# Two of the second half's four experts, and its gate logits, move from the last head's turn into the first, with expert weights in buffers of their own and new issue orders

### Which function is being tuned?

```python
xn = _layernorm(x)                               # per core: 1024 tokens x 128
# attention: 8 heads, gated delta rule over the tokens
for h in heads:
    S = S * exp(g_t); delta = b_t * (v_t - k_t @ S)
    S = S + outer(k_t, delta); o_t = q_t @ S
s = (rmsnorm(o) * o_norm_w * sigmoid(gate)) @ Wo.T
# feed-forward: every token through all 4 experts, one result kept
logits = xn @ Wg + bg;  idx = argmax(softmax(logits))
h = gelu(xn @ W1[e] + b1[e])                     # 128 -> 512
y = h @ W2[e] + b2[e]                            # 512 -> 128
g = silu(y[idx]);  out = x + s * g
```

### What does the change do?

The expert weights get buffers of their own for the whole kernel, and the second load, with the waits for it, goes. The units of the second half are taken in the order of experts 2, 3, 0, 1. The eight units of experts 2 and 3, the four logits and the comparisons go into the first turn, which gets orders of its own (FIRST); eight units stay in LAST. A buffer `keep` holds two of the comparisons until the end. The orders of FILL, TURN and LAST are all new; TURN has no H step any more.

```diff
@@ -71,10 +71,12 @@
 E1, F1 = 4, 4
 CHOICES = 8
 GROUPS = T // HALF
-EARLY_EXPERTS = E1
-EARLY_UNITS = EARLY_EXPERTS * F1
-
-NARROW_UNITS = EARLY_UNITS + 2 * F1
+UNITS = GROUPS * E1 * F1
+
+ORDER = tuple((0, n) for n in range(E1)) + ((1, 2), (1, 3), (1, 0), (1, 1))
+
+FILL_UNITS, FIRST_UNITS = E1 * F1, (E1 + 2) * F1
+NARROW_UNITS = FIRST_UNITS + F1
 
@@ -129,37 +131,46 @@
 
 
 TURN = {
-    "pe": """L1a -C0d -C0s L1b -C1r +Pa -C1d Va H0b -C1s -C2r X1 -C2d L2a -C2s -C3r +Pk G1 -C3d L2b L3a -C3s -C4r
-        -C4d H1c -C4s L3b -C5r X2 -C5d Vb -C5s +Pq -C6r L4a -C6d G2 -C6s L4b -C7r L5a -C7d X3 Pg -Oa
-        -Ob G3 +Pv L5b X4 L6a H4a G4 L6b -Na X5 -Nb G5 +M0 +L0a +M2 +L0b -Wa -Wb X6 Ka Kb G6 +M4""".split(),
-    "act": """-C0d Sv e3 L1 -C1d +Ba +Ue -C2d +Ul X1 -C3d H +Pk Va -C4d L2 +F h4 -C5d L3 +Sk X2 Vb -C6d +Pq L4
-        -C7d +Z X3 Pg -Oa +Sq e5 -Ob +Pv L5 X4 +Q L6a L6b -Na X5 -Nb h6 X6 Ka Kb G6""".split(),
-    "dve": """-C0s -C1r G0 Y0 L0 -C1s -C2r L1 -C2s -C3r +E -C3s G1 -C4r +T01 -C4s +T02 -C5r +T03 L2 Y1 -C5s -C6r
-        L3 -C6s G2 -C7r +T11 Y2 +T12 +T13 L4 +D G3 +Sq Y3 +T21 L5 +T22 G4 +T23 Y4 L6a L6b +Dq -Ra
-        -Rb G5 -Wa Y5 -Wb +M3 Eg +M4 Eq""".split(),
-    "pool": """L1a L1b L2a L2b L3a L3b L4a L4b L5a -Oa -Ob L5b L6a L6b +L0a +L0b +J""".split(),
+    "pe": """L1a -C0d -C0s L1b -C1r +Pa -C1d -C1s -C2r L2a -C2d Va -C2s -C3r +Pk -C3d -C3s X1 L2b G1 -C4r -C4d L3a
+        -C4s Vb -C5r X2 -C5d L3b -C5s +Pq -C6r G2 -C6d L4a -C6s X3 -C7r L4b -C7d L5a Pg -Oa -Ob +Pv G3 L5b X4
+        -Na L6a L6b G4 X5 -Nb G5 +M0 +L0a +M2 -Wa X6 +L0b -Wb G6 Ka Kb +M4""".split(),
+    "act": """-C0d Sv e3 H L1 -C1d +Ba +Ue -C2d +Ul -C3d +Pk X1 L2 Va -C4d +F X2 -C5d L3 h4 Vb -C6d +Sk +Pq -C7d L4 Pg
+        +Sq X3 -Oa +Pv L5 -Ob X4 e5 +Z L6a L6b -Na X5 -Nb X6 +Q h6 G6 Ka Kb""".split(),
+    "dve": """-C0s -C1r G0 L0 -C1s L1 -C2r Y0 -C2s -C3r +E -C3s G1 -C4r +T01 -C4s +T02 -C5r +T03 Y1 -C5s L2 -C6r G2
+        -C6s L3 -C7r +T11 L4 +T12 +T13 +Sq Y2 +D G3 +T21 L5 +T22 Y3 +T23 G4 Y4 L6a L6b -Ra +Dq -Rb G5 Y5 +M3 -Wa
+        -Wb Eg +M4 Eq""".split(),
+    "pool": """L1a L1b L2a L2b L3a L3b L4a L4b L5a -Oa L5b -Ob L6a L6b +L0a +L0b +J""".split(),
 }
 FILL = {
-    "pe": """Pa u0 b u1 l0 u2 Pk d0 u3 d1 u4 l1 u5 u6 d2 u7 l2 j5c Pq d3 d4 u8 d5 u9 d6 d7 d8 u10 u11 d9 u12 Pv
-        d10 u13 d11 l3 u14 d12 u15 d13 d14 j14c d15 M0 x L0a H0u M2 L0b M4""".split(),
-    "act": """Ba Ue b Ul v0 v1 v2 m0 Pk v3 v4 e0 m1 F v5 v6 v7 Pq v8 w0 v9 h1 Sk m2 Sq v10 Z v11 Pv w1 Q v12 v13
-        v14 m3 v15 h2 w2 w3 x""".split(),
-    "dve": """E T01 T02 T03 T11 T12 T13 Sq D Dq T21 T22 T23 s0 b x M3 M4""".split(),
-    "pool": """L0a L0b J x""".split(),
+    "pe": """u0 u1 Pa u2 b u3 d0 Pk u4 u5 d1 l0 d2 u6 d3 u7 Pq u8 u9 d4 d5 l1 u10 l2 d6 d7 Pv u11 l3 u12 d8 d9 d10
+        u13 u14 d11 u15 M0 M2 d12 d13 d14 d15 M4 L0a j14c x L0b""".split(),
+    "act": """v0 v1 Ba v2 v3 b Ue Pk v4 v5 e0 Ul v6 m0 Pq w0 v7 v8 v9 m1 F m2 Sk Sq Pv h2 v10 Z v11 w1 v12 v13 v14 m3
+        v15 Q w2 w3 h1 x""".split(),
+    "dve": """T01 T02 T03 E T11 T12 T13 D Dq T21 Sq T22 T23 b s0 M3 s1 x M4""".split(),
+    "pool": """L0a L0b J""".split(),
+}
+FIRST = {
+    "pe": """l4 L1a +Pa Va +Pk L1b l5 X1 l6 l7 L2a L2b Vb G1 u16 L3a X2 L3b u17 L4a u18 L4b G2 u19 d16 +Pq d17 u20 X3
+        L5a u21 d18 d19 L5b G3 +Pv X4 u22 G4 L6a L6b u23 d20 d21 X5 d22 d23 G5 +L0a +M0 +M2 Pg +L0b X6 Ka G6 Kb
+        +M4""".split(),
+    "act": """Sv h6 e3 +Ba H +Ue m4 +Ul L1 m5 +Pk m6 Va X1 m7 +F L2 v16 X2 v17 Vb v18 v19 L3 +Pq v20 X3 +Sk +Z v21 L4
+        w4 L5 X4 v22 +Pv L6a +Sq L6b v23 +Q X5 h4 w5 Pg X6 x1 Ka G6 Kb""".split(),
+    "dve": """G0 Y0 L0 +E L1 +T01 G1 L2 +T02 Y1 +T03 G2 Y2 L3 s2 +T11 +T12 +T13 +D G3 L4 Y3 L5 G4 +T21 +T22 L6a +T23
+        +Sq Y4 L6b +Dq Eq s3 G5 +M3 Y5 Eg +M4""".split(),
+    "pool": """L1a L1b L2a L2b L3a L3b L4a L4b L5a L5b L6a L6b +L0a x +L0b +J""".split(),
 }
 LAST = {
-    "pe": """-C0d H0a -C0s -C1r L1a L1b -C1d -C1s H0b -C2r -C2d X1 H1a -C2s L2a -C3r H1b -C3d H1c -C3s L2b L3a
-        -C4r G1 -C4d Va L3b -C4s X2 -C5r L4a -C5d G2 -C5s L4b -C6r Vb -C6d X3 -C6s L5a z0 L5b -C7r G3 -C7d u16
-        Pg -Oa X4 -Ob G4 -Na u17 d16 -Nb u18 X5 L6a L6b u19 d17 G5 -Wa d18 u20 X6 -Wb Ka u21 Kb d19 u22 G6 d20
-        C0d d21 C0s z1 u23 C1r u24 C1d l4 C1s u25 C2r d22 C2d d23 C2s u26 C3r d24 C3d l5 C3s u27 l6 C4r u28 C4d
-        d25 C4s u29 C5r u30 Oa C5d d26 C5s d27 C6r d28 C6d u31 l7 C6s d29 Sa C7r Na d30 C7d d31 Sb Ob Ia Nb Wa
+    "pe": """-C0d L1a -C0s L1b -C1r -C1d Va -C1s u24 -C2r -C2d X1 -C2s L2a -C3r -C3d L2b -C3s G1 -C4r -C4d L3a -C4s
+        L3b -C5r X2 -C5d L4a -C5s G2 -C6r L4b -C6d X3 -C6s Vb G3 -C7r L5a L5b -C7d X4 Pg -Oa -Ob G4 -Na L6a L6b
+        -Nb X5 -Wa G5 Ka u25 -Wb X6 Kb u26 G6 u27 C0d d24 C0s d25 C1r C1d u28 C1s d26 C2r C2d z0 C2s u29 C3r z1
+        u30 C3d Sa C3s Oa C4r u31 C4d d27 C4s d28 C5r C5d d29 C5s d30 C6r C6d Na C6s Sb C7r C7d d31 Ob Ia Nb Wa
         Ib Wb""".split(),
-    "act": """-C0d L1 -C1d -C2d X1 H h7 -C3d L2 Sv -C4d Va y0 X2 L3 -C5d -C6d Vb X3 L4 -C7d Pg -Oa X4 z0 v16 -Ob
-        L5 z1 v17 e8 -Na v18 L6a X5 v19 e9 L6b -Nb v20 Ka v21 X6 Kb w4 G6 v22 C0d v23 C1d v24 C2d v25 w5 m4 v26
-        C3d m5 v27 m6 C4d C5d v28 Oa v29 C6d v30 v31 m7 e10 w6 Na C7d w7 Ob Nb h11 y1""".split(),
-    "dve": """-C0s -C1r G0 -C1s Y0 -C2r L0 -C2s -C3r L1 -C3s -C4r G1 -C4s L2 Y1 -C5r L3 -C5s G2 -C6r Y2 -C6s L4
-        -C7r G3 Y3 G4 Y4 L5 -Ra L6a G5 -Rb Y5 -Wa Eg -Wb L6b Eq C0s C1r C1s C2r C2s C3r C3s C4r C4s C5r C5s C6r
-        z1 ra C6s C7r s1 Ra s2 rb Rb Wa Wb""".split(),
+    "act": """-C0d Sv L1 h11 -C1d H -C2d X1 -C3d Va -C4d L2 v24 X2 -C5d L3 y0 L4 h7 -C6d X3 Vb L5 -C7d X4 Pg -Oa e10
+        -Ob -Na L6a L6b -Nb X5 v25 Ka X6 Kb z0 v26 G6 C0d C1d v27 v28 C2d v29 C3d Oa C4d v30 v31 C5d e8 w6 C6d
+        C7d Na Ob w7 Nb y1""".split(),
+    "dve": """-C0s -C1r G0 -C1s Y0 -C2r L0 -C2s -C3r -C3s L1 -C4r G1 -C4s L2 -C5r Y1 -C5s L3 -C6r G2 L4 Y2 -C6s -C7r
+        G3 Y3 L5 G4 -Ra Y4 -Wa -Rb G5 Y5 L6a Eg -Wb L6b C0s Eq C1r C1s C2r C2s C3r C3s C4r ra C4s C5r C5s C6r
+        C6s C7r Ra rb s4 Rb Wa Wb""".split(),
     "pool": """L1a L1b L2a L2b L3a L3b L4a L4b L5a L5b -Oa -Ob L6a L6b""".split(),
 }
 
-        q2, kst, vs = e["q2"], e["kst"], e["vs"]
+        q2, kst, vs = (sb(n, [2, T]) for n in ("q2", "kst", "vs"))
...
-        e_y = [None] + [half_of(x[:].rearrange("p c v -> p (c v)"), n) for x, n in ((st, 0), (st, 1), (dl, 0))]
+        mid_hid = [half_of(x[:, 1, :], n) for x in (kst, vs) for n in range(2)]
+        hid_late = [half_of(x[:], n) for x in (cv, al) for n in range(2)]
+        late_y = [half_of(ks[:, 0, :], n) for n in range(2)]
+        e_y = [y_out[:, 0:HALF], half_of(st[:].rearrange("p c v -> p (c v)"), 0),
+               half_of(st[:].rearrange("p c v -> p (c v)"), 1), half_of(dl[:].rearrange("p c v -> p (c v)"), 0),
+               y_out[:, HALF:T], half_of(dl[:].rearrange("p c v -> p (c v)"), 1), late_y[0], late_y[1]]
         e_logit = [half_of(x[:], n) for x in (osb, o2) for n in range(2)]
-
-        y1_late = sb("y1_late", [HALF])
-
-        w1_late, w2_late, wg_late = (at, ar), (cq, aw), sumt
-        hid_late = [half_of(x[:], n) for x in (cv, al) for n in range(2)]
-        y_late = [None, y1_late[:]] + [half_of(ks[:, 0, :], n) for n in range(2)]
-        logit_late = [half_of(x[:, 0, :], n) for x in (q2, aqk) for n in range(2)]
-        above_late = [x.bitcast(U32) for x in (half_of(gt[:, 0, :], 0), half_of(gt[:, 0, :], 1), half_of(kst[:, 0, :], 0))]
-        unit_late = lambda pair, n: chunk(pair[(n - EARLY_UNITS) // (2 * F1)], (n - EARLY_UNITS) % (2 * F1))
-        e_above = [half_of(x[:, 1, :], n).bitcast(U32) for x, n in ((gmt, 0), (gmt, 1), (aqk, 0))]
+        e_above = [x.bitcast(U32) for x in (half_of(gmt[:, 1, :], 0), half_of(gmt[:, 1, :], 1), half_of(aqk[:, 1, :], 0))]
+        kept = [half_of(keep[:], n).bitcast(U32) for n in range(2)]
+
+        hidden = lambda n: (e_hid if n < FILL_UNITS else mid_hid if n < FIRST_UNITS else hid_late)[n % 4]
         e_b1, e_b2, e_bg = e_vec[:, 0:E1 * F1], e_vec[:, E1 * F1:E1 * (F1 + 1)], e_vec[:, E1 * (F1 + 1):E1 * (F1 + 2)]
-        b_up, b_down, b_logit = (b_l[0], b_l[1], b_g[0]), (b_g[1], b_o[0]), b_o[1]
+        b_ups = (b_l[0], b_l[1], b_g[0])
+        up_bank = lambda n: (b_ups[n % 3] if n < FILL_UNITS or n >= NARROW_UNITS else b_o[0] if n < FIRST_UNITS else b_x[0])
+        b_down = (b_g[1], b_o[0], b_g[1], b_o[0], b_o[1], b_o[1], b_x[1], b_g[1])
+        b_logit = (b_o[1], b_o[0])
         o_last, norm_last = b_o[::-1], (b_g[0], b_l[0])
-        down_late, l_late = (b_x[1], b_x[1], b_g[1], b_x[1]), b_x[0]
         counters = Counters(nc, ctx)
         sem, upto = counters.sem, counters.upto
...
@@ -366,18 +378,6 @@
         @block.sync
         def _(sp):
             counters.start(sp)
-            sp.wait_ge(stat, upto(stat, ITEMS - 1))
-            sp.wait_ge(sqr, upto(sqr, ITEMS - 1))
-            sp.wait_ge(qqd, upto(qqd, ITEMS - 1))
-            for n in range(2):
```

(170 more changed lines are left out.)

### Where does the old version spend its time?

How to read it: one execution, slowest core, us unless ns; L and a number is a source line. 1 busy time by engine, 2 the same in 40 slices (tenths; PEclk the granted TensorE clock), 3 DMA queues, 4 the chain that set the end, 5 groups by cost and what they waited for, 6 DMA issues and landing times.

```text
span 607.8 us, 21911 instructions; the slowest of 8 cores (586.4 to 607.8 us)
## 1 busy us (share of the span) xinstructions
PE 540.6 (89%) x9535; PEld 349.2 (57%) x9535; DVE 406.1 (67%) x676; ACT 373.6 (61%) x637; POOL 297.6 (49%) x331
## 2 busy tenths in 40 slices
PE   0888879987799999999989989998998998999997
PEld 0343434434467576656657666765765765776553
DVE  6899714475787757677876878877797686324216
ACT  4138767755555664766577577767747764447544
POOL 1000020029759547756785877686678678632000
PEclk9999878886678788899999999999999999579999
DMA  7900000000000000000000000000000002300000
GB/s 224 299 5 2 0 1 1 0 1 2 3 4 2 3 3 4 2 3 2 4 3 3 3 3 4 3 2 4 5 3 2 5 3 72 90 2 1 2 0 36
DMA packets 5376, 12.30 MB, mean 20 GB/s; under 512 B 480, under 2 KB 2592, under 8 KB 4896
## 3 DMA queue, kind: packets, MB, share of 16 engines
q1 hardware_dynamic: 5280, 10.89, 6.0%
HBM read 10.37 MB, written 0.52 MB: 18 GB/s over the span
## 4 chain that ended last, share of the span: by engine, by line
PE 66%; DVE 10%; issue 5%; ACT 5%; POOL 0%; DVEq 0%; SPq 0%; ACTq 0%; POOLq 0%
PE bank L398 49%; PE wide L398 15%; DVE ks L951 2%; PE bank L403 2%; DVE st L1061 1%; DVE aw L934 1%; DVE al L937 1%; ACT at L740 1%; ACT at L808 1%; ACT aw L816 1%; DVE gm L1021 1%; DVE sumt L973 1%; DVE small L976 1%; DVE rt L1054 0%; ACT dl L846 0%
## 5 line engine op out<-in xcount | busy, mean ns | idle before, releaser
L1144 POOL TENSOR_TENSOR kq<-kq,dec 128x512 f32<-128x512 f32 x96 | 113.0, 1177 | 67.9 <-PE bank L398 65.5
L398 PE MATMUL wide<-xn,packs 128*128 128x512 f32 x128 | 73.2, 701 | 4.0 <-SPq L109 2.9
L398 PE MATMUL bank<-kq,ks 128*32 128x32 f32 (+2 forms) x2944 | 67.4, 211 | 4.7 <-POOL ks L1147 4.5
L1147 POOL TENSOR_TENSOR ks<-ks,dec 128x256 f32<-128x256 f32 x96 | 68.8, 717 | 0.0
L398 PEld LDWEIGHTS bank<-kq,ks 128*32 128x32 f32 (+1 forms) x2944 | 55.6, 121 | 22.9 <-issue 8.6
L846 ACT ACTIVATE dl<-bank 128x128 f32<-128x128 f32 x64 | 17.8, 277 | 68.2 <-PE bank L398 68.1
L1144 POOL TENSOR_TENSOR kq<-kq,al 128x512 f32<-128x512 f32 x16 | 24.8, 1549 | 62.1 <-PE bank L398 62.1
L1061 DVE SCALAR_TENSOR_TENSOR st<-st,etot,bank 128x128 f32<-128x128 f32 x48 | 16.4, 342 | 46.4 <-PE bank L398 46.4
L398 PEld LDWEIGHTS bank<-gm,akk 32*32 32x32 f32 (+1 forms) x2432 | 38.4, 116 | 15.7 <-issue 7.7
L398 PE MATMUL bank<-gm,akk 32*32 32x16 f32 (+2 forms) x2432 | 43.8, 190 | 0.3 <-issue 0.3
L398 PEld LDWEIGHTS bank<-xb,gmc 32*32 32x32 f32 (+1 forms) x2304 | 29.9, 115 | 19.9 <-issue 11.3
(11 more groups left out here) (275 smaller groups left out, 1318.5 us busy)
## 6 DMA issues: line engine op xcount, KB each, us to landing
packs<-in_packs SPq DMA_DIRECT2D x1, 2104.0 KB, 18.2
z_wab<-in_wab SPq DMA_DIRECT2D x1, 1152.0 KB, 11.4
kst<-in_w SPq DMA_DIRECT2D x1, 1024.0 KB, 16.2
vs<-in_w SPq DMA_DIRECT2D x1, 1024.0 KB, 16.2
z_x_tok<-in_x SPq DMA_DIRECT2D x2, 256.0 KB, 5.1
z_x_chan<-in_x_t SPq DMA_DIRECT2D x1, 512.0 KB, 8.7
at<-in_w SPq DMA_DIRECT2D x1, 512.0 KB, 4.0
cq<-in_w SPq DMA_DIRECT2D x1, 512.0 KB, 3.9
```

Source lines behind the costliest of these rows:

```text
L398: return nc.tensor.matmul(out, lhsT, rhs, start=start, stop=stop, **tile)
L1144: G.tensor_tensor(x, x, ahead[:, part].unsqueeze(1).unsqueeze(3).to_broadcast([P, 2, n // 2, h]), ALU.mult).then_inc(lup, 1)
L1147: G.tensor_tensor(x, x, each(behind[:, part], h), ALU.mult).then_inc(lup, 1)
```

### How fast was the old version?

| what | us |
|---|---|
| time, median of 3 runs | 596.2 |
| lowest and highest run | 594.63, 596.77 |
| span of the profiled execution, its slowest core (core 2) | 607.8 |
| span of core 4 in the same execution | 586.4 |
| die 0 and die 1, median span | 596.2, 588.8 |
| TensorE busy on core 2 | 540.6 (89%) |
| VectorE, ScalarE, GpSimd busy on core 2 | 406.1, 373.6, 297.6 |

### What happened to the run time?

Slower: a run takes 1.5% more time than it did.

The changed kernel takes 605.16 us (603.4 to 606.91, four runs) against 595.41 us before (593.96 to 596.77): the recorded ratio is 1.0154, with a 95% interval of 1.0122 to 1.0185. By the medians it is slower by 9.75 us.

The account below looks back on a forecast made before the run. TensorE was taken to set the time in the last 62 us. The terms summed as 596.2 - 13 (end) + 2 (first turn) - 2 (middle turns) = 583 us, range 574 to 596.

Parts of the forecast that it names:

- The end: Last 62 us: TensorE sets the time at full clock; 12 to 14 us of 17.2 us moved out gained.
- The first turn: First turn: takes the same 17.2 us, denser work brings the clock up; +2 us, between -6 and +8.
- The rival in which the clock stayed low: First turn stays at the low clock and grows by 21 us: about 602 us; 0.12 for slower by over 0.5%.
- The middle turns: Six middle turns: three unread products go, 0.43 us each; with the new orders -1 to -2 us in all.

### Why was the prediction wrong?

The forecast was 583 us, as 596.2 - 13 at the end + 2 in the first turn - 2 in the middle; the time is 605.16 us. The main cause of the slowdown is the new orders of the six middle turns, which hold no part of the two experts. With those orders put alone into the kernel before, it took 613.26 us, and its middle turns went from 307.9 to 324.9 us, as the 324.5 us of the changed kernel. With the old ones put back into the changed kernel, the middle turns took 310.9 us and the kernel 589.12 and 593.05 us; in a third execution (597.58 us) two cores stood near a clock of 0.81 for 145 to 151 us, and the middle turns of the other six took 309.8 us.

- **The end: right in size, partly by luck.** It was argued that TensorE leads in the last 62 us at full clock, and that 12 to 14 us of the 17.2 us of products moved out (20 products of 512 columns, those of two experts for half of the tokens and the gate logits) would come back. The last turn up to the last head's chain went from 57.6 to 51.1 us and the tail from 39.3 to 32.9 us: 12.9 us. But the clock did not stay: in the last turn its median went from 0.91 to 0.83. That is 7 us more at the half clock, which costs up to 3.5 us (an estimate from these clocks and lengths). Five unread products left the last turn too, some 2 us at 0.43 us each. No run separates these from the move and the new order of the last turn, so the 12.9 us is a sum of terms of which the forecast had one.
- **The first turn: near in size, and its clock rose as argued.** It was argued that its slow clock came from lack of work and would rise with the 20 products, for +2 us. Its clock went from 0.71 and 0.77 to 1.00 and 0.96, and the stage up to the first head's first state grew by 3.0 us. Its orders and those of the stage ahead of it are new too, and no run tells what the work alone did. The rival in which the clock stayed low and the kernel took 602 us came close to the time for a reason that did not happen. The Trainium skill, "TensorE: Matmul & The Clock Gate", section "What's actually happening", says that the throttled clock is the default and that activity releases it; this turn agrees, with 1.00 where 0.71 had been.
- **The middle turns: the step that failed.** "with the new orders that is -1 to -2 us in all" took the orders for neutral and the unread products for a cost. The six turns took 16.6 us more. The term was given the wrong sign because TensorE's 53.36 us busy of 57 were read as work alone, at a clock that would stay. How long the engines wait for one another between the pieces of that work depends on the order, and the four strings of the middle turns had been exchanged for others whose cost the forecast did not look at.
- **What the 16.6 us are.** At full clock a middle turn takes 52.19 us instead of 50.97 (medians over cores), with TensorE waiting 5.2 to 5.4 us in it instead of 2.5 to 3.5, mostly for copies of ScalarE and VectorE: six times 1.2 is 7 us. The other 9 to 10 us go with the clock, 0.99 over the six turns before and 0.96 after (medians): 31 of 36 middle turns were at full clock throughout before, 21 of 48 after.
- **The unread products.** Without them the kernel before took 609.52 us instead of 595.41 and its middle turns ran at a clock of 0.95 instead of 0.99, none of 24 at full clock throughout. In the changed kernel with the old orders they were worth 6 us (316.8 against 310.9). But put back into the new orders they cost 6.3 us (330.8 against 324.5) and the clock stayed at 0.96. So their loss is one part, and the new places of the levels (the small products that build a head) and of the chain steps the larger one: 7.7 us without the products (316.8 to 324.5), 19.9 us with them (310.9 to 330.8). Which single step's place costs most was not tried; nor was the order of one engine alone.
- **What the move itself does to the middle.** With the old orders put back, 2 to 3 us of the middle turns stayed (310.9 and 309.8 us against 307.9). The turn behind the first took 53.3 us at a clock of 0.96, where it took 51.1 us at 0.99 before. The forecast had no such term.
- **The slowest core.** The median core lost 5.1 us in the profiles, the kernel 9.75 us. The time is that of the slowest of eight cores, and the dips of the clock come at other places on each: after the change the middle turns took from 320.4 to 330.6 us, before it from 306.1 to 308.9 us. In the four executions after the change the slowest core was 8.1 us behind the median one on average (4.7 to 10.5), in 13 of the kernel before 4.7 us (1.2 to 10.9). A row of one core does not show this term, and the forecast, read from core 4, left it out.

### What carries over to other kernels?

When a change moves work and also brings new orders, cost the turns that repeat first: 16.6 us over six turns took more than the 12.9 us that a good move of 17 us of work gave back. To see whether the move or the order is at fault, keep the one and put back the other, in both directions; here the two runs gave 324.9 and 310.9 us for the same stage, where the mixed change had hidden a gain of about 5 us on the median core. Before taking unread products out of a stage where TensorE is near its limit, look at the granted clock with and without them.

### What did the runs show of the hardware?

Taking 18 products of about 0.43 us out of a stage in which TensorE was busy for 94% of the time (289.62 of 308.09 us) made the kernel 13 to 14 us slower: the mean granted clock of the stage fell from 0.99 to 0.95. TensorE's longest wait in that stage was 0.7 us with the products and without them, and its waits summed to 17 us with them and 22 us without (core 1).

In the changed kernel, the longest wait of TensorE in a turn at full clock was 0.8 us, and the next turn, with the same instructions and again no wait over 0.8 us, had stretches at the lower of the two levels (1.2 GHz), a mean of 0.94. The Trainium skill, "TensorE: Matmul & The Clock Gate", section "HAM oscillation — how this bites in real kernels", explains such dips by idle gaps between groups of products, in which TensorE waits for a transfer; here the dip came without a long gap, after waits that were short and many, 5.3 us in all of 52.19.

The extra work at one place also did not carry over: with 17 us more in it the first turn ran at 1.00 and 0.96, but the 57 us behind it fell from 1.00 to 0.93. With the old orders in the middle turns the turn behind the first still fell from 0.99 to 0.96 (medians over cores). The products put back into the new orders did not lift the clock either, 0.96 with and without them: what a product with an unread result is worth depended on the order around it.
